# Two graph attentions: target scores from three bf16 parts and a bf16 one-hot, products with the identity as transposes

## The diff under test

The target scores are split once per attention, by five chained VectorE instructions, into three bf16 parts whose sum is the float32 score; the one-hot becomes bf16, the product gives three columns per head, and VectorE reduces them before it adds the source score (an instruction more). In the first attention the products with the identity are now issued as transposes.

```diff
+def three_parts(v, ch, parts, rest, x):
+    ch.do(v.tensor_copy(parts[:, :, 0, :], x))
+    ch.do(v.tensor_tensor(rest, x, parts[:, :, 0, :], ALU.subtract))
+    ch.do(v.tensor_copy(parts[:, :, 1, :], rest))
+    ch.do(v.tensor_tensor(rest, rest, parts[:, :, 1, :], ALU.subtract))
+    ch.do(v.tensor_copy(parts[:, :, 2, :], rest))
...
 # first attention
-        hot_t = [c.sb(f"hot_t{b}", [P, BLOCK]) for b in range(RING)]
+        hot_t = [c.sb(f"hot_t{b}", [P, BLOCK], BF16) for b in range(RING)]
-        tgt = [c.sb(f"tgt{b}", [P, 2, H]) for b in range(WIDE)]
+        tgt = [c.sb(f"tgt{b}", [P, 2, 3 * H], BF16) for b in range(WIDE)]
...
+                if k == 0:
+                    act.wait_ge(s_split, 5)
                 for h, a in bins(k, b):
-                    ins = act.copy(tgt[b][:, h:h + 1, :], g.tgt[:, bass.ds(a, 1), 0:H])
+                    ins = act.copy(tgt[b][:, h:h + 1, :], parts[:].rearrange("p a c h -> p a (c h)")[:, bass.ds(a, 1), :])
...
-                    mm = pe.matmul(p_t[:, at:at + H], hot_t[b % RING][:, t * P:(t + 1) * P], tgt[b][:, t // HALF_TILES, :],
+                    mm = pe.matmul(p_t[:, at:at + 3 * H], hot_t[b % RING][:, t * P:(t + 1) * P], tgt[b][:, t // HALF_TILES, :],
...
-                    pe.matmul(in_lane(p_loc[0:LANES, :])[...], local[...], g.ident[:], start=True, stop=True)
-                    mm = pe.matmul(in_lane(p_e[0:LANES, :])[...], score[...], g.ident[:], start=True, stop=True)
+                    pe.transpose(in_lane(p_loc[0:LANES, :])[...], local[...], g.ident[:])
+                    mm = pe.transpose(in_lane(p_e[0:LANES, :])[...], score[...], g.ident[:])
...
-                        mm = pe.matmul(p_back[:, at:at + LANES], in_lane(lane_from)[...],
-                                       g.ident[0:LANES, 0:LANES], start=True, stop=True)
+                        mm = pe.transpose(p_back[:, at:at + LANES], in_lane(lane_from)[...],
+                                          g.ident[0:LANES, 0:LANES])
...
         def _(v):
+            three_parts(v, Chain(v, s_split), parts[:], rest[:], g.tgt[:, :, 0:H])
             v.memset(same[:, 0:1], 0.0)
...
-                v.tensor_tensor(x, group_rows(b)[:, :, :, W:ROW].rearrange("p i t h -> p t i h"),
-                                p_t[:, 0:LANES * TILES].rearrange("p (t i h) -> p t i h", t=TILES, h=H),
-                                ALU.add).then_inc(s_part, 1)
+                v.tensor_reduce(x.rearrange("p t i h -> p (t i) h"), p_t[:, 0:3 * LANES * TILES].rearrange(
+                    "p (m c h) -> p m h c", c=3, h=H), AX.X, ALU.add).then_inc(s_part, 1)
                 v.wait_ge(s_part, n + 1)
+                v.tensor_tensor(x, x, group_rows(b)[:, :, :, W:ROW].rearrange("p i t h -> p t i h"),
+                                ALU.add).then_inc(s_term, 1)
+                v.wait_ge(s_term, n + 1)
...
 # second attention: hot_t, tgt and the split alike
             v.tensor_copy(iota, g.iota[:]).then_inc(s_iota, 1)
+            three_parts(v, Chain(v, s_split), parts[:], rest[:], g.tgt[:, :, 0:T])
...
-                v.tensor_tensor(x, row[b][:, :, :, f], there, ALU.add).then_inc(s_read, 1)
+                v.tensor_reduce(x, there, AX.X, ALU.add).then_inc(s_read, 1)
                 v.wait_ge(s_read, k + 1)
+                v.tensor_tensor(x, x, row[b][:, :, :, f], ALU.add).then_inc(s_term, 1)
+                v.wait_ge(s_term, k + 1)
```

More of the change, by code:

```diff
@@ L1639, in softmax_sum @@
         aim = [c.sb(f"aim{b}", [P, BLOCK], I32) for b in range(RING)]
-        hot_t = [c.sb(f"hot_t{b}", [P, BLOCK]) for b in range(RING)]
+        hot_t = [c.sb(f"hot_t{b}", [P, BLOCK], BF16) for b in range(RING)]
         hot = [c.sb(f"hot{b}", [P, TILES, P]) for b in range(4)]
         gap = [c.sb(f"gap{b}", [P, TILES, P]) for b in range(2)]
-        tgt = [c.sb(f"tgt{b}", [P, 2, H]) for b in range(WIDE)]
+        tgt = [c.sb(f"tgt{b}", [P, 2, 3 * H], BF16) for b in range(WIDE)]
+        parts, rest = c.sb("parts", [P, N_BINS, 3, H], BF16), c.sb("rest", [P, N_BINS, H])
+        s_split, s_term = c.sem("split"), c.sem("term")
         raw, low, score, less = (c.sb(n, [P, 2, TILES, GROUP, H]) for n in "raw low score less".split())
@@ L1791, in take @@
                 for t in range(TILES):
-                    at = t * LANES + b % GROUP * H
-                    mm = pe.matmul(p_t[:, at:at + H], hot_t[b % RING][:, t * P:(t + 1) * P], tgt[b][:, t // HALF_TILES, :],
+                    at = (t * GROUP + b % GROUP) * 3 * H
+                    mm = pe.matmul(p_t[:, at:at + 3 * H], hot_t[b % RING][:, t * P:(t + 1) * P], tgt[b][:, t // HALF_TILES, :],
                                    start=True, stop=True)
@@ L1801, in lanes @@
                 for t in range(TILES):
[L1802 to L1805, removed]
+                    pe.transpose(in_lane(p_loc[0:LANES, :])[:, t // HALF_TILES, t % HALF_TILES, :],
+                                 local[:, side(b), t].rearrange("p i h -> p (i h)"), g.ident[:])
+                    mm = pe.transpose(in_lane(p_e[0:LANES, :])[:, t // HALF_TILES, t % HALF_TILES, :],
+                                      score[:, side(b), t].rearrange("p i h -> p (i h)"), g.ident[:])
                 mm.then_inc(s_lane, 1)
@@ L1813, in back @@
                         at = (side_at * TILES + t) * LANES
-                        mm = pe.matmul(p_back[:, at:at + LANES], in_lane(lane_from)[:, t // HALF_TILES, t % HALF_TILES, :],
-                                       g.ident[0:LANES, 0:LANES], start=True, stop=True)
+                        mm = pe.transpose(p_back[:, at:at + LANES], in_lane(lane_from)[:, t // HALF_TILES, t % HALF_TILES, :],
+                                          g.ident[0:LANES, 0:LANES])
                 mm.then_inc(s_back, 1)
@@ L1944, in attention_sum @@
         row = [c.sb(f"row{b}", [P, TILES, heads, f + 1]) for b in range(UNROLL)]
-        hot_t = [c.sb(f"hot_t{b}", [P, BLOCK]) for b in range(2)]
-        tgt = [c.sb(f"tgt{b}", [P, 2, T]) for b in range(UNROLL)]
+        hot_t = [c.sb(f"hot_t{b}", [P, BLOCK], BF16) for b in range(2)]
+        tgt = [c.sb(f"tgt{b}", [P, 2, 3 * T], BF16) for b in range(UNROLL)]
+        parts, rest = c.sb("parts", [P, N_BINS, 3, T], BF16), c.sb("rest", [P, N_BINS, T])
+        s_split, s_term = c.sem("split"), c.sem("term")
         val = [c.sb(f"val{b}", [P, TILES, heads]) for b in range(UNROLL)]
@@ L1982, in bring_tgt @@
                 tick(act, s_tick)
+                if k == 0:
+                    act.wait_ge(s_split, 5)
                 for h, a in bins(k, b):
-                    ins = act.copy(tgt[b][:, h:h + 1, :], g.tgt[:, bass.ds(a, 1), 0:T])
+                    ins = act.copy(tgt[b][:, h:h + 1, :], parts[:].rearrange("p a c h -> p a (c h)")[:, bass.ds(a, 1), :])
                 ins.then_inc(s_tgt, 1)
@@ L2012, in take @@
                 for t in range(TILES):
-                    mm = pe.matmul(p_t[b % 2][:, t * T:(t + 1) * T], hot_t[b % 2][:, t * P:(t + 1) * P],
+                    mm = pe.matmul(p_t[b % 2][:, t * 3 * T:(t + 1) * 3 * T], hot_t[b % 2][:, t * P:(t + 1) * P],
                                    tgt[b][:, t // HALF_TILES, :], start=True, stop=True)
@@ L2040, in score @@
                 x = val[b][:]
-                there = p_t[b % 2][:, 0:TILES * T].rearrange("p (t w) -> p t w", t=TILES)
-                v.tensor_tensor(x, row[b][:, :, :, f], there, ALU.add).then_inc(s_read, 1)
+                there = p_t[b % 2][:, 0:TILES * 3 * T].rearrange("p (t c w) -> p t w c", t=TILES, c=3)
+                v.tensor_reduce(x, there, AX.X, ALU.add).then_inc(s_read, 1)
                 v.wait_ge(s_read, k + 1)
+                v.tensor_tensor(x, x, row[b][:, :, :, f], ALU.add).then_inc(s_term, 1)
+                v.wait_ge(s_term, k + 1)
                 v.scalar_tensor_tensor(x, x, 0.2, x, ALU.mult, ALU.max).then_inc(s_val, 1)
```

## What the kernel has to compute

```python
# first attention (4 heads of 32)
xp = (x @ W).reshape(N, H, F)
s_src = jnp.einsum('nhf,hf->nh', xp, a_src)
s_tgt = jnp.einsum('nhf,hf->nh', xp, a_tgt)
e = _elu(s_src[src] + s_tgt[tgt], ELU_ALPHA)
m = jax.ops.segment_max(e, tgt, num_segments=N)
ex = jnp.exp(e - m[tgt])
denom = jax.ops.segment_sum(ex, tgt, num_segments=N)
msg = (ex / denom[tgt])[:, :, None] * xp[src]
out = jax.ops.segment_sum(msg, tgt, num_segments=N)
# second attention (8 heads of 16)
e = left[src] + right[dst]
e = jnp.where(e >= 0, e, NEG_SLOPE * e)
w = jnp.exp(e)
denom = jax.ops.segment_sum(w, dst, num_segments=n)
msg = emb[src] * (w / denom[dst])[:, :, None]
out = jax.ops.segment_sum(msg, dst, num_segments=n)
```

## Where the time went without the edit

| What | Value |
|---|---|
| median of 3 runs | 4605.52 us (4601.67 to 4607.77) |
| profiled execution, its span | 4614.8 us, 4613.0 us |
| busy: TensorE, VectorE, ScalarE, GpSimd | 3343.8, 2692.3, 1317.7, 3237.8 us |
| 1700 to 1900 us (first attention), of 200 us: TensorE, VectorE, GpSimd busy | 170.16, 132.57, 151.36 us, granted clock 0.54 |
| 2900 to 3100 us (second attention), of 200 us: the same | 169.31, 132.28, 153.30 us, granted clock 0.53 |
| L2042, the second attention's addition of the target score | 206 ns each, 208 times |
| L1804, the first attention's products of scores with the identity | 64.7 us busy, 208 records |
| L2013, the second attention's target products | 342.0 us busy, 1664 records |

### Its profile

The page is one execution under the profiler, slowest core; times in us unless marked ns, Lnnn a source line. Parts: engine busy times, 40 slices in busy tenths (PEclk is TensorE's granted clock), DMA queues, the critical chain, the costliest instruction groups (busy, mean ns, idle before and its releaser), DMA issues. The chain is left out here.

```text
span 4613.0 us, 80412 instructions
## 1 busy us (share of the span) xinstructions
PE 3343.8 (72%) x21318; PEld 2819.3 (61%) x21318; DVE 2692.3 (58%) x9128; ACT 1317.7 (29%) x4702; POOL 3237.8 (70%) x3364
## 2 busy tenths in 40 slices
PE   3898888889578888888758888888878444444443
PEld 2565665666478888888657787778864333333333
DVE  6787777766356666666656666666555333333332
ACT  4344344444344554454432212121213000000000
POOL 4777777777477777777447777777751777777776
PEclk8999999999655555555655555555568555555555
DMA  4555555452334444444212223232225222222222
GB/s 93 116 109 101 91 91 92 90 95 41 101 99 109 106 110 104 110 106 107 49 53 65 69 74 83 80 84 61 56 59 220 53 53 54 54 53 53 53 53 58
DMA packets 490322, 381.64 MB, mean 83 GB/s; under 512 B 307248, under 2 KB 442266, under 8 KB 486539
## 3 DMA queue, kind: packets, MB, share of 16 engines
q1 hardware_dynamic: 383368, 192.17, 17.4%
q0 software_dynamic: 106496, 184.24, 16.7%
HBM read 327.54 MB, written 33.83 MB: 78 GB/s over the span
## 5 line engine op out<-in xcount | busy, mean ns | idle before, releaser
L1186 POOL DMA_INDIRECT rel_row<-tab,rel_index x832 | 787.1, 946 | 380.0 <-issue 241.2
L1186 POOL DMA_INDIRECT mlp_row<-tab,mlp_index x832 | 822.3, 988 | 307.6 <-issue 251.0
L1186 POOL DMA_INDIRECT att_row<-tab,att_index x832 | 808.5, 972 | 265.0 <-issue 245.2
L1186 POOL DMA_INDIRECT gat_row<-tab,gat_index x832 | 798.7, 960 | 272.7 <-issue 231.8
L1572 PE MATMUL rel_ps_sum<-rel_row,rel_hot 128*128 128x128 f32 x1664 | 425.7, 437 | 615.6 <-DMA rel_row<-tab,rel_index 612.5
L1572 PEld LDWEIGHTS rel_ps_sum<-rel_row,rel_hot 128*128 128x128 f32 x1664 | 370.4, 328 | 670.8 <-issue 663.2
L2021 PE MATMUL att_ps_sum<-att_row,att_hot 128*128 128x136 f32 x1664 | 438.3, 443 | 137.3 <-DVE acc L1500 133.1
L1500 DVE TENSOR_TENSOR acc<-acc,rel_ps_sum 128x128 f32 x416 | 119.5, 287 | 669.1 <-PE rel_ps_sum L1572 638.7
L1823 PE MATMUL gat_ps_sum<-gat_row,gat_hot 128*128 128x136 f32 x1664 | 425.4, 433 | 115.3 <-DVE gat_row L1885 115.2
L2021 PEld LDWEIGHTS att_ps_sum<-att_row,att_hot 128*128 128x128 f32 x1664 | 376.7, 322 | 206.1 <-DVE acc L1500 201.0
L1823 PEld LDWEIGHTS gat_ps_sum<-gat_row,gat_hot 128*128 128x128 f32 x1664 | 372.6, 318 | 130.6 <-issue 125.6
(11 more groups left out here) (275 smaller groups left out, 6027.0 us busy)
## 6 DMA issues: line engine op xcount, KB each, us to landing
mlp_aim<-in_dst SPq DMA_DIRECT2D x416, 128.0 KB
gat_aim<-in_dst SPq DMA_DIRECT2D x416, 128.0 KB
mlp_row<-in_edge_attr SPq DMA_DIRECT2D x416, 64.0 KB
tab<-n_stage SPq DMA_DIRECT2D x25, 1024.0 KB
mlp_row<-tab,mlp_index POOLq DMA_INDIRECT x832
gat_row<-tab,gat_index POOLq DMA_INDIRECT x832
att_row<-tab,att_index POOLq DMA_INDIRECT x832
rel_row<-tab,rel_index POOLq DMA_INDIRECT x832
```

Of the source, the lines that this page charges most:

```text
L1186: gp.indirect_dma_start(rows[n][b][:, t, :], None, tables[n], bass.IndirectOffsetOnAxis(index[b][:, n, t:t + 1], axis=0)).then_inc(s_g[b], 16)
```

## Timing with the edit

The kernel now needs 0.56% more time.

| | before | after |
|---|---|---|
| median | 4605.61 us (8 runs) | 4633.06 us (8 runs, 4623.48 to 4635.56) |
| ratio, 95% interval | | 1.0056 (1.0046 to 1.0067) |
| span of the profiled execution | 4613.0 us | 4628.4 us |
| TensorE, VectorE, GpSimd busy | 3343.8, 2692.3, 3237.8 us | 2670.0, 2753.4, 3260.3 us |
| first attention, first gather to end of last | 1198.3 to 2258.7: 1060.4 us | 1195.5 to 2254.3: 1058.9 us |

TensorE has 674 us less to do and the kernel takes 27 us longer. The two profiled executions lie only 15.4 us apart, since the one of the kernel before took 4614.8 us, 9 us above its median. Its gathers are some 3 ns longer even in the last layer, where nothing was changed (946 against 944 ns), which makes about 2.5 us per layer, an estimate from these two means.

The account below looks back on a forecast made before the run. GpSimd's gathers were taken to set the pace in both attentions, with TensorE's saving mostly hidden. The terms -5 - 4 + 1.5 + 1 = -6.5 us gave 4599 us, range 4586 to 4610.

Parts of the forecast that it names:

- That GpSimd sets the pace and nearly all of TensorE's saving is hidden: Both attentions: 832 gathers floor at 1040 us; TensorE's savings, at least 170 us per attention plus 111 us, almost all hidden.
- That a longer VectorE step is hidden, and that its load costs the gathers 1 to 3 us: Second attention: extra sum and wider reduce, roughly 60 us busy, hidden; 6% more VectorE load stretches gathers, costing 1 to 3 us.
- The prediction's strongest way to a slower kernel: Second attention: VectorE's added instructions slow every gather by 20 ns, 17 us, giving 4616 us; chance of slower 0.11.
- 5 us gained in the first attention because GpSimd waits less: First attention: of GpSimd's waits for TensorE and ScalarE's index, some 8 us exceed usual issue; 5 us gained.
- 4 us gained in the tail of the first attention: After the last gather, the last eight blocks' 5.0 + 3.6 us of TensorE lane turns become half: 4 us gained.
- 1.5 us lost at the start by the split: First attention's start: five chained VectorE instructions ahead of the start flag delay the first gather, 1.5 us lost.

## Afterwards

### Why the prediction was wrong

**The main cause.** The kernel became 27 us slower (4633.1 against 4605.6 us) because 95 more of GpSimd's gathers in the second attention were held up by VectorE. The change makes VectorE's score step there 0.30 us longer per block (a reduce of 257 ns and an addition of 212 ns in place of one addition of 206 ns). VectorE's instructions keep nearly the same place against GpSimd's gathers, because the step starts when rows land. The step's extra time moves the instructions behind it, those of the sort and the relation weights (side work for the last layer) that work in SBUF alone, from the gap between two gathers onto the start of the next. Such a gather cannot go on until the instruction has ended. 175 of 832 gathers took over 1.00 us instead of 80, GpSimd's busy time grew from 808.5 to 829.9 us, and GpSimd sets the pace. With the longer step alone put on the old float32 products the kernel took 4636.5 us; without it, on the new bf16 products and with two of the three parts left out of the score, 4602.6 us; with the second attention as before, 4599.1 us.

**That GpSimd sets the pace and nearly all of TensorE's saving is hidden: right.** TensorE's busy time fell by 674 us (at least 170 us in each attention's target products and 111 us in the products with the identity were forecast; about 280 us each and 109 us came). With the short score step, the second attention took 1054.8 us with float32 products and 1054.8 us with bf16 products.

**That a longer VectorE step is hidden, and that its load costs the gathers 1 to 3 us: this step failed.** The prediction saw gathers of 972 ns in the second attention and 946 ns in the last layer, put the difference down to VectorE's busy share, and scaled it by 6%. The mean hid two kinds of gather: most at 0.94 us, 80 over 1.00 us. What stretches them is not load: a copy in PSUM of 0.53 us per block, added ahead of the sort's instruction, kept VectorE busy 94.9 us longer and made the changed kernel 22.9 us faster (4610.1 us). The prediction's strongest way to a slower kernel, 20 ns on every gather of the second attention, 17 us, was near the size of what came (26 ns on the mean, 21.4 us in the profile), but by luck: most gathers kept their length, and 95 more were stretched, by some 0.2 us each.

**5 us gained in the first attention because GpSimd waits less: the waits fell, the stage hardly did.** GpSimd's idle time did fall by 7.1 us, its waits for TensorE from 18.1 to 7.9. But the gathers themselves grew by 6.9 us, from 960 to 968 ns, and again with instructions that work in SBUF alone over their starts. The second of the lanes' scans met a gather's start 23 times before, at a cost of 10.1 us, and 25 times after, at 15.8 us (here the gather ends 0.76 us after the scan, not 0.82); the target's transposed one-hot (L1484) cost 1.7 us so before and 4.5 us after. From the first gather to the last the stage is 1.5 us shorter.

**4 us gained in the tail of the first attention: wrong.** Turning into lanes and back did become cheaper (65.4 to 41.5 us and 92.5 to 30.0 us in all), but after the last gather of the stage that is not what ends last: GpSimd idled 73.56 us until the next layer released it before and 73.61 us after. The timeline there shows VectorE's chain of pairs that fade and add each half block, and VectorE is busy for 54.6 of the 68 us from 2259 to 2327 us. The rows of that stretch should have been read before a gain was put on it. GpSimd's rows there, before and then after:

```profile
2332.30 0.44 POOL L913 MEMSET acc<- 128x408 f32 x1 [73.56 <-DVEq L876]
```

```profile
2327.95 0.44 POOL L913 MEMSET acc<- 128x408 f32 x1 [73.61 <-DVEq L876]
```

**1.5 us lost at the start by the split: right.** The five instructions run from 1192.76 to 1194.15 us, and the first gather waited 12.30 us instead of 10.97:

```profile
1195.47 0.95 POOL L1186 DMA_INDIRECT gat_row<-tab,gat_index  x1 [12.30 <-ACT gat_index L1177]
```

**The first attention's parts together.** With the change in the first attention alone the kernel took 4599.1 us against 4604.9 us. These 5.8 us can't be put down to that attention: from its first gather to its last it took 1057.8 us in the profile against 1060.4 us before, and 7.2 us of the difference between the two profiled executions lie in the second attention, whose code is the same.

### What to carry to other kernels

Where GpSimd's indirect gathers set the pace, look at the spread of their lengths, not the mean: find what runs on VectorE as a long one starts (for a tensor_scalar, also in its first 0.46 us), and keep instructions that work in SBUF alone off the starts of gathers, by their place in the order or by an operand in PSUM. An instruction added to an engine with time to spare is not free if the engine's later work is timed against another engine by a shared event. A gain at the end of a stage is counted only after reading which engine ends it.

### What the runs showed of the hardware that was not expected

A VectorE instruction on SBUF alone that is in progress over the first 0.12 us of an indirect gather holds the gather up until the instruction ends, and 0.82 us follow. In the profiled executions of all seven kernels (before, after and the five experiments) 889 gathers of the second attention began with such an instruction at least 0.05 us old and 0.15 us from its end, and 883 of them were stretched. With an operand in PSUM it was 24 of 895, and all 24 belong to the second kind below. With the one-hot's instruction (128 x 512, 0.68 us) reading its row of numbers from SBUF instead of PSUM, the gather at 2403 us, which has it over its start, went from 0.94 to 1.19 us. In the run with the added copy, the sort's first instruction (L399) starting 0.07 us after a gather's start cost nothing. At the handover from one such instruction to the next a few hundredths of a microsecond decide: in the kernel before, L399 ended over the first 0.12 us of a gather 46 times, with L401 at once behind it. Where it ended up to 0.050 us into the gather (9 times), L401 went first and the gather took 1.45 to 1.47 us; where it ended 0.054 us into it or later (37 times), the gather went first and took 0.94 or 0.95 us. One of the nine:

```profile
2967.29 0.69 DVE L399 TENSOR_TENSOR words<-words_in 128x512 f32<-128x512 f32 x1
...
2967.89 0.68 DVE L401 TENSOR_TENSOR words<-words_in 128x512 f32<-128x512 f32 x1
2967.93 1.47 POOL L1186 DMA_INDIRECT att_row<-tab,att_index  x1 [0.30 <-issue]
```

There is a second kind, which the rule above misses. A tensor_scalar of the sort across partitions (L446, L454, in SBUF alone, 0.75 us) that starts 0.10 to 0.46 us after a gather's start also holds it up: 46 of 47 such gathers took longer than 0.97 us and ended 0.12 us after the instruction did. Of 106 gathers with a tensor_tensor in the same place (L399, L401, L355 or L361, in SBUF alone too), none was stretched. With both rules each of the 952 gathers over 0.97 us in the second attentions of the seven kernels is accounted for, 906 by the first and 46 by the second. An example from the run with the added copy:

```profile
2922.31 1.30 POOL L1186 DMA_INDIRECT att_row<-tab,att_index  x1 [0.30 <-issue]
2922.74 0.75 DVE L446 TENSOR_SCALAR H<-H,turn_sign 128x1024 f32<-128x1024 f32 x1
```
